# A first attention whose value products run for two blocks together, with a fourth buffer of exponentials

## The chip, the core and the metric
The kernel runs on one core of one Trainium2 chip, in one launch. The metric is the device time of that launch in microseconds (us). Three runs of the kernel before took 1079.73, 1080.01 and 1080.28 us; the median is 1080.01 us.

## What is computed
The program is two layers of a small perceiver over `x` (16 batches of 64 tokens, 128 wide) and a context `ctx_768` (16 batches of 1601 rows, 96 wide). The change touches only the first operation of the first layer, a cross attention of 16 heads of width 8:

```
q = q_tokens @ Wq.T                      # layer-normalised x, 16 x 64 x 128
k = kv_tokens @ Wk.T ; v = kv_tokens @ Wv.T      # context, 16 x 1601 x 96
attn = einsum('bhqd,bhkd->bhqk', q, k) * scale
attn = softmax(attn, axis=-1)
out = einsum('bhqk,bhkd->bhqd', attn, v) ... @ Wo.T
```

All else (a recurrence, an expert layer, a second, quantised attention, a causal attention, a mixture of experts) comes after it and is the same in both kernels.

## The kernel before, in words
The first attention runs as a software pipeline over the 16 batches, written out by hand. A **step** `s` works on three batches at once: it projects keys and values of batch `b0 = s`, finds the largest score of every head and query of batch `b1 = s - 1`, and computes scores, exponentials and value products of batch `b2 = s - 2`. There are 19 steps (`STEPS`). Every step has 13 **blocks** `c` (`NC`): the 1601 context rows are 12 blocks of 128 and one of 65.

In the order in which TensorE meets them within a block (function `xattn0_attend`):

- **scores** (L270): four products of block `c`, two into each of PSUM banks 4 and 5. Each half waits until ScalarE has taken the exponentials of the same half of the block before.
- **keys** (L329, blocks 0 to 3; only 65 columns in block 3) or **value projections** (L340, twelve small products in blocks 4 to 6, three in block 7). ScalarE copies the result out (L413, L423); the next such group waits for that copy, since both use bank 7.
- **largest** (L303): four products on quarters of the array make one unit; VectorE reduces it (L447). The four banks 0 to 3 hold two units, so unit `i` waits for the reduction of unit `i - 2`. Of a batch's 16 units, 12 are spread over blocks 0 to 8 of its step (one each, but two in blocks 2, 5 and 8), and the first four of the next batch stand in blocks 11 and 12, two in each.
- **values** (L284, then L288, eight instructions each): block `c - 1`'s exponentials times the values, as 128x32 tiles in float32, summed over the blocks in bank 6. The last block of a batch follows at the end of block 12.
- in block 9 the **turn** (L360): a transpose of the negated maxima, which waits until VectorE has reduced them (`nm_ready`). Behind it VectorE copies them (L482), then takes the largest absolute value of the next context (L441, 1.80 us), then reduces the units of block 11.
- in block 11 of some steps the **finish** (L378): sixteen instructions that gather two finished batches (the steps with `fin_of(s)`: 4, 6, 8, 10, 12, 14, 16, 17, 18).

ScalarE takes the exponentials of a block in two halves (L405) into one of three buffers `PB`. A buffer is free again when the values of the block that was in it are done (`pv_done`). Each engine executes its instructions in the order of the program.

Of the kernel before, what the change touches and what calls it, by code (L numbers as in the profile page):

```python
# [21 lines left out]
P = 128  # L22
B, T, C = 16, 64, 128
# [3 lines left out]
NC = (KV + P - 1) // P  # L27
H0, D0 = 16, 8
BANK = 512
# [6 lines left out]
def rows_of(c):  # L36

    return min(P, KV - c * P)
# [45 lines left out]
def ln_scalar(k, act, ps):  # L84
    nc, r = k.nc, k.ln_round
    act.wait_ge(k.ln_var, r + 1)
    nc.scalar.activation(k.rstd[:, :], k.rstd[:, :], ACT.Sqrt).then_inc(k.ln_root, 1)
    for half in range(2):
        act.wait_ge(k.ln_turned, 2 * r + half + 1)
        nc.scalar.copy(k.XNT[:, half * BANK:(half + 1) * BANK], ps[:, half, :]).then_inc(k.ln_cols, 1)  # L90
# [95 lines left out]
def xattn0_attend(k, ctx, d):  # L186


    nc = k.nc
    KX, VX, CT, CH, CL, KF, K1, K2 = k.KX, k.VX, k.CT, k.CH, k.CL, k.KF, k.K1, k.K2  # L190
    PB, QC, QD, PS, Qr = k.PB, k.QC, k.QD, k.PS, k.Qr
# [7 lines left out]
    s_full, exp_done, pv_done, po_evac, fin_full, r_ready, fin_done = [sem(x) for x in (  # L199
        "s_full exp_done pv_done po_evac fin_full r_ready fin_done").split()]  # L200
# [7 lines left out]
    with nc.Block() as block:  # L208
# [39 lines left out]
        def _(pe):  # L248
# [26 lines left out]
            def values(b, c):  # L275
                pe.wait_ge(exp_done, 26 * b + 2 * c + 2)
                if c == 0:
                    pe.wait_ge(v_done, 4 * b + 4)
                    if b >= 1:
                        pe.wait_ge(po_evac, b)  # L280
                kv, pb = rows_of(c), PB[(b + c) % 3]
                for j in range(4):
                    at = (c * 4 + j) * VW
                    nc.tensor.matmul(PO[32 * j:32 * j + 32, 0:192], VX[b % 3][0:kv, at:at + 32],  # L284
                                     pb[0:kv, 256 * j:256 * j + 192], start=(c == 0), stop=(c == NC - 1))
                for j in range(4):
                    at = (c * 4 + j) * VW + 25
                    last = nc.tensor.matmul(PO[32 * j:32 * j + 32, 192:256], VX[b % 3][0:kv, at:at + 32],  # L288
                                            pb[0:kv, 256 * j + 192:256 * j + 256], start=False,
                                            stop=(c == NC - 1), skip_group_check=True)  # L290
                last.then_inc(pv_done, 1)

            def largest(b, i):
                jp, hp, n = UNITS[i]
                o, w = KPIECES4[n]
                if i == 0:
                    pe.wait_ge(kx_full, KXN * b + KXN)
                if b > 0 or i >= 2:
                    pe.wait_ge(mx_red, NU * b + i - 1)
                for r in range(2):  # L300
                    for half in range(2):
                        own = slice(32 * (2 * hp + r), 32 * (2 * hp + r) + 32)
                        last = nc.tensor.matmul(PS[64 * half:64 * half + 64, 2 * (i % 2) + r, 0:w],  # L303
                                                QC[own, b, 2 * jp + half, :], KX[b % 3][own, 2 * jp + half, o:o + w],
                                                start=True, stop=True)
                last.then_inc(mx_full, 1)

            for s in range(STEPS):
                b0, b1, b2, b3 = s, s - 1, s - 2, s - 3
                for c in range(NC):  # L310
# [36 lines left out]
                    if b0 < B:  # L347
                        if b0 == 0 and c == min(OWN):
                            pe.wait_ge(q_done, 4)
                        for i in units_at(c, True):  # L350
                            largest(b0, i)
                    if 0 <= b2 < B and c >= 1:
                        values(b2, c - 1)
                    if c == TURN and 0 <= b1 < B:
                        pe.wait_ge(nm_ready, b1 + 1)
# [26 lines left out]
                if 0 <= b2 < B:  # L382
                    values(b2, NC - 1)

        @block.scalar
        def _(act):
            ln_scalar(k, act, PS[:, 0:2, :])
            for j in range(4):
                act.wait_ge(q_full, j + 1)
                if j >= 2:  # L390
                    act.wait_ge(q_done, j - 1)
                nc.scalar.copy(Qr[:, j % 2, :].rearrange("p (a n) -> p a n", a=2),
                               PS[:, 2 * (j % 2) + 2:2 * (j % 2) + 4, :]).then_inc(q_high, 1)
            for s in range(STEPS):
                b0, b2 = s, s - 2
                for c in range(NC):
                    if 0 <= b2 < B:
                        kv = rows_of(c)
                        for half in range(2):
                            act.wait_ge(s_full, 26 * b2 + 2 * c + half + 1)  # L400
                            if half == 0 and 13 * b2 + c >= 3:
                                act.wait_ge(pv_done, 13 * b2 + c - 2)
                            if b2 == 0 and c == 0 and half == 0:
                                act.wait_ge(q_done, 4)
                            nc.scalar.activation(PB[(b2 + c) % 3][0:kv, BANK * half:BANK * half + BANK],  # L405
                                                 PS[0:kv, 4 + half, :], ACT.Exp, scale=scale).then_inc(exp_done, 1)
                    if b0 < B and c in KSLOT:
                        n = KSLOT[c]
                        o, w = KPIECES[n]
                        act.wait_ge(kp_full, 4 * b0 + n + 1)  # L410
                        if b0 >= 1:
                            act.wait_ge(k2_done, 4 * (b0 - 1) + n + 1)
                        nc.scalar.copy(KF[:, o:o + w], PJ[:, 0:w]).then_inc(kf_done, 1)  # L413
                    if b0 < B and c in VSLOT:
                        n = VSLOT[c]
                        act.wait_ge(vp_full, 4 * b0 + n + 1)
                        if b0 >= 3:
                            act.wait_ge(pv_done, NC * (b0 - 2))
                        else:
                            act.wait_ge(v_ones, b0 + 1)  # L420
                        m, kv = (4, P) if n < 3 else (1, rows_of(NC - 1))
                        dst = VX[b0 % 3][0:kv, 16 * VW * n:16 * VW * n + 4 * VW * m]
                        nc.scalar.copy(dst.rearrange("p (x e) -> p x e", e=VW)[:, :, 1:33],  # L423
                                       PJ[0:kv, 0:m * P].rearrange("p (x e) -> p x e", e=32)).then_inc(v_done, 1)
# [165 lines left out]
def project_and_add(k, lhsT, wT):  # L590

    with k.nc.Block() as block:
        @block.tensor
        def _(pe):
            for half in range(2):
                project_tiles(k, lhsT, wT, half)

        @block.vector
        def _(vec):
            add_tiles(k, vec)  # L600
    k.add_round += 1
# [19 lines left out]
def xattn0(k, d):  # L621
    nc = k.nc
    with ExitStack() as ctx:
        def sb(name, shape, dt=F32):
            return ctx.enter_context(nc.sbuf_tensor(name, shape, dt))
        k.QC = sb("QC", [P, B, 4, T], F16)
        k.QD = [sb(f"QD{j}", [P, 2, 4, 2, T], F16) for j in range(2)]
        k.KX = [sb(f"KX{j}", [P, 4, KV], F16) for j in range(3)]
        k.VX = [sb(f"VX{j}", [P, NC * 4 * VW + 24]) for j in range(3)]
        k.CT = [sb(f"CT{j}", [KD, KV]) for j in range(2)]  # L630
        k.CH = [sb(f"CH{j}", [KD, KV], F16) for j in range(2)]
        k.CL = [sb(f"CL{j}", [KD, KV], F16) for j in range(2)]
        k.KF = sb("KF", [P, KV])
        k.K1 = [sb(f"K1_{j}", [P, KV], F16) for j in range(2)]
        k.K2 = [sb(f"K2_{j}", [P, KV], F16) for j in range(2)]
        k.PB = [sb(f"PB{j}", [P, 1024]) for j in range(3)]
        k.WH, k.WL = sb("WH16", [KD, 2 * C], F16), sb("WL16", [KD, 2 * C], F16)
        k.WA = sb("WA", [P, 8])
        k.raw = sb("raw", [P, RAW])[:, :]
        raw_weights(k)  # L640
        k.Qr = k.PB[0][:, :].bitcast(F16).rearrange("p (a n) -> p a n", a=2)
        k.WqT4 = k.PB[1][:, 0:4 * P].rearrange("p (a n) -> p a n", a=4)
        k.lowmask = sb("lowmask", [P, 1])
        k.R = sb("R", [P, 4, 2, T])
        k.MP = sb("MP", [P, 8, 4])
        k.NM = sb("NM", [P, 8])
        k.mrow = sb("mrow", [8, P], F16)
        k.rden = sb("rden", [P, 2 * T])
        k.AT = k.XNT
        k.w_sums, k.w_total = [ctx.enter_context(nc.semaphore(name)) for name in ("w_sums", "w_total")]  # L650
        xattn0_attend(k, ctx, d)
        k.ln_round += 1
        project_and_add(k, k.AT, k.Wo0T[:, :])
# [1336 lines left out]
```

## Time and profile before

| | |
|---|---|
| median of three runs | 1080.01 us |
| the profiled execution | 1079.87 us, span 1078.1 us |
| TensorE matmul busy | 828.6 us (77%) |
| VectorE busy | 698.9 us (65%) |
| ScalarE busy | 533.1 us (49%) |
| mean granted TensorE clock | 0.815 of 2.4 GHz |

The span runs from the first to the last instruction; the launch's own time is 1.77 us more. A busy share says how long an engine's units were in use, not whether the engine sets the pace. The first attention's steps take the first 460 us or so of the span.

### The profile page before, as it was taken

The numbers are of one execution on the slowest core, as the hardware profiler recorded it, in microseconds if no ns is written. First come the engines' busy times: TensorE is split into PE (matmuls) and PEld (weight loads), VectorE is DVE, ScalarE is ACT, GpSimd is POOL, SyncE is SP. The second block draws the span as 40 slices with busy tenths as digits, with TensorE's granted clock in tenths as the row PEclk, the third lists the DMA queues.
The fourth block names the chain that finished last, engine by engine and source line by source line (L and its number), as shares of the span: only waits on it lengthen the run. The fifth ranks groups of instructions, "written<-read, shape, count | busy, mean of one in ns | idle before, by whom it ended". The sixth has DMA issues, their size and how long they took to land. (4 is left out here: it accounts for less than half of the span.)

```text
span 1078.1 us, 24051 instructions
## 1 busy us (share of the span) xinstructions
PE 828.6 (77%) x9741; PEld 522.6 (48%) x9744; DVE 698.9 (65%) x1081; ACT 533.1 (49%) x886; POOL 315.8 (29%) x367
## 2 busy tenths in 40 slices
PE   4579999999999999969785715355669879645697
PEld 1236666656656565532364301113528658423486
DVE  4467777777777777644366459898753343455996
ACT  2237667676666767722300039795625335233343
POOL 5765544444444541000640012223300000000910
PEclk9559999999999999966965755555569989866698
DMA  7322323322322112000000067000000000032000
GB/s 218 94 70 71 86 73 85 82 73 71 93 72 71 48 48 48 3 1 0 1 2 1 0 162 203 0 0 1 0 0 2 1 2 2 1 132 105 1 2 21
DMA packets 17824, 52.39 MB, mean 49 GB/s; under 512 B 4667, under 2 KB 7355, under 8 KB 17083
## 3 DMA queue, kind: packets, MB, share of 16 engines
q1 hardware_dynamic: 17723, 50.95, 17.4%
q8 instruction: 75, 1.23, 0.5%
q14 instruction: 26, 0.21, 0.1%
HBM read 30.70 MB, written 0.52 MB: 29 GB/s over the span
## 5 line engine op out<-in xcount | busy, mean ns | idle before, releaser
L447 DVE TENSOR_REDUCE MP<-PS 128x2 f32<-128x800 f32 (+1 forms) x256 | 244.0, 989 | 105.4 <-PE PS L303 104.7
L405 ACT ACTIVATE PB<-PS 128x512 f32<-128x512 f32 (+1 forms) x416 | 225.6, 594 | 126.7 <-PE PS L270 126.0
L270 PE MATMUL PS<-QD,KX 128*128 128x256 f16 (+1 forms) x832 | 131.8, 277 | 2.0 <-ACT PB L405 0.6
L284 PE MATMUL PS<-PB,VX 128*32 128x192 f32 (+1 forms) x1664 | 110.5, 338 | 0.7 <-ACT PB L405 0.7
L303 PE MATMUL PS<-KX,QC 32*64 32x400 f16 (+1 forms) x1024 | 83.4, 362 | 13.5 <-DVE MP L447 8.6
L519 POOL CAST K<-KF 128x512 f16<-128x512 f32 x64 | 33.1, 518 | 182.2 <-ACT KF L413 181.6
L1078 POOL PARTITION_ALL_REDUCE gall<-gmax x6 | 2.1, 358 | 271.4 <-DVE gmax L1071 188.2
L270 PEld LDWEIGHTS PS<-QD,KX 128*128 128x128 f16 (+1 forms) x832 | 65.4, 99 | 31.6 <-ACT PB L405 8.3
L1149 DVE TENSOR_REDUCE AM<-VS (+1 forms) x32 | 58.2, 1820 | 8.8 <-ACT VS L1220 8.0
L1213 ACT CAST Q<-QI 96x1089 bf16<-96x1089 int8 (+1 forms) x32 | 35.0, 1100 | 56.3 <-DVE QI L1144 55.3
L521 POOL TENSOR_TENSOR K<-KF,K 128x512 f16<-128x512 f32 x64 | 60.6, 947 | 5.1
L288 PE MATMUL PS<-PB,VX 128*32 128x64 f32 (+1 forms) x1664 | 61.5, 219 | 0.0
L288 PEld LDWEIGHTS PS<-PB,VX 128*32 128x32 f32 (+1 forms) x1664 | 54.3, 110 | 13.6
L284 PEld LDWEIGHTS PS<-PB,VX 128*32 128x32 f32 (+1 forms) x1664 | 33.1, 108 | 46.4 <-issue 23.9
L1144 DVE TENSOR_SCALAR QI<-VS,rsc 128x1601 int8 (+3 forms) x48 | 54.2, 1132 | 1.4 <-POOL Q L1178 1.4
L1220 ACT ACTIVATE VS<-PS,pack_all,osc 128x1601 f32 (+1 forms) x32 | 53.8, 1681 | 2.0 <-PE PS L1193 1.9
L1193 PE MATMUL PS<-Q,qd2v 96*128 96x512 bf16 x64 | 24.0, 533 | 38.7 <-POOL Q L1178 19.5
L1391 ACT COPY PT<-PS 128x512 f32<-128x512 f32 x64 | 27.4, 515 | 49.9 <-PE PS L1346 49.9
L512 POOL TENSOR_TENSOR CL<-CT,CH 96x1601 f16<-96x1601 f32 x16 | 51.6, 3228 | 1.3
L303 PEld LDWEIGHTS PS<-KX,QC 32*64 32x64 f16 x1024 | 23.8, 104 | 58.0 <-DVE MP L447 30.3
L1419 DVE TENSOR_REDUCE mxa<-PS 128x1 f32<-128x1601 f32 x16 | 29.2, 1825 | 30.5 <-PE PS L1334 30.5
L1356 PE MATMUL PS<-VS,PT 128*64 128x128 f32 (+1 forms) x832 | 49.0, 275 | 0.0
(312 smaller groups left out, 1743.6 us busy)
## 6 DMA issues: line engine op xcount, KB each, us to landing
KX<-K SPq DMA_DIRECT2D x192, 100.1 KB, 2.4
CT<-in_ctxT SPq DMA_DIRECT2D x16, 600.4 KB, 4.4
VS<-in_ctxT SPq DMA_DIRECT2D x16, 600.4 KB, 5.0
W<-in_W1T SPq DMA_DIRECT2D x1, 2048.0 KB, 9.8
W<-in_W2T SPq DMA_DIRECT2D x1, 2048.0 KB, 13.3
pack_early<-in_pack_early SPq DMA_DIRECT2D x1, 1613.5 KB
raw<-in_pack_raw SPq DMA_DIRECT2D x1, 1152.0 KB, 12.0
lists<-in_lists SPq DMA_DIRECT2D x1, 1024.0 KB, 4.6
```

Source lines behind the costliest of these rows:

```text
L270: last = nc.tensor.matmul(PS[0:rows_of(c), 4 + half, 256 * (j % 2):256 * (j % 2) + 256], KX[b % 3][:, j, c * P:c * P + rows_of(c)], QD[b % ...
L284: nc.tensor.matmul(PO[32 * j:32 * j + 32, 0:192], VX[b % 3][0:kv, at:at + 32], pb[0:kv, 256 * j:256 * j + 192], start=(c == 0), stop=(c == ...
L288: last = nc.tensor.matmul(PO[32 * j:32 * j + 32, 192:256], VX[b % 3][0:kv, at:at + 32], pb[0:kv, 256 * j + 192:256 * j + 256], start=False ...
L303: last = nc.tensor.matmul(PS[64 * half:64 * half + 64, 2 * (i % 2) + r, 0:w], QC[own, b, 2 * jp + half, :], KX[b % 3][own, 2 * jp + half, ...
L405: nc.scalar.activation(PB[(b2 + c) % 3][0:kv, BANK * half:BANK * half + BANK], PS[0:kv, 4 + half, :], ACT.Exp, scale=scale).then_inc(exp_d ...
L447: nc.vector.tensor_reduce(k.MP[:, 4 * jp + 2 * hp:4 * jp + 2 * hp + 2, n], PS[:, 2 * (i % 2):2 * (i % 2) + 2, 0:KPIECES4[n][1]], AX.X, ALU ...
L512: nc.gpsimd.tensor_tensor(CL[b % 2][:, :], CT[b % 2][:, :], CH[b % 2][:, :], ALU.subtract).then_inc(split_done, 1)
L521: nc.gpsimd.tensor_tensor(K2[b % 2][:, o:o + w], KF[:, o:o + w], K1[b % 2][:, o:o + w], ALU.subtract).then_inc(k2_done, 1)
L1144: nc.vector.tensor_scalar(QI[j][0:rows, :], src, k.rsc[0:rows, level:level + 1], None, ALU.mult).then_inc(qi_ready, 1)
L1149: nc.vector.tensor_reduce(k.AM2[:, bass.ds(level * B + b, 1)], V[:, bass.ds(b, 1), 0:KV].rearrange("p b n -> p (b n)"), AX.X, ALU.max, app ...
L1220: nc.scalar.activation(V[:, bass.ds(b, 1), 0:KV].rearrange("p b n -> p (b n)"), src, ACT.Identity, bias=bias, scale=k.osc[:, level:level + 1],
L1356: last = nc.tensor.matmul(ps[half_of(b), 7, 0:P], PT[0:kv, c * P + 64 * (b % 2):c * P + 64 * (b % 2) + 64], k.V[0:kv, b, c * P:(c + 1) * P ...
```

## The change
In steps that have values to compute, TensorE no longer computes the values of block `c - 1` in every block `c >= 1`. In blocks 2, 4, ..., 12 it computes those of blocks `c - 2` and `c - 1` one behind the other; blocks 1, 3, ..., 11 have none. The last block's values stay at the end of block 12. There are four buffers of exponentials, taken in turn over all blocks of all batches, and ScalarE waits for the values of the block four before in place of three before.

```
-                kv, pb = rows_of(c), PB[(b + c) % 3]
+                kv, pb = rows_of(c), PB[(NC * b + c) % 4]
...
-                    if 0 <= b2 < B and c >= 1:
+                    if 0 <= b2 < B and c >= 2 and c % 2 == 0:
+                        values(b2, c - 2)
                         values(b2, c - 1)
...
-                            if half == 0 and 13 * b2 + c >= 3:
-                                act.wait_ge(pv_done, 13 * b2 + c - 2)
+                            if half == 0 and NC * b2 + c >= 4:
+                                act.wait_ge(pv_done, NC * b2 + c - 3)
...
-                            nc.scalar.activation(PB[(b2 + c) % 3][0:kv, BANK * half:BANK * half + BANK],
+                            nc.scalar.activation(PB[(NC * b2 + c) % 4][0:kv, BANK * half:BANK * half + BANK],
...
-        k.PB = [sb(f"PB{j}", [P, 1024]) for j in range(3)]
+        k.PB = [sb(f"PB{j}", [P, 1024]) for j in range(4)]
```

No other engine's order changes, nor the number of any kind of instruction. On TensorE, in step 3, this stands before the change from the three value projections of block 7 to the turn of block 9 (`PB` are the exponentials, `VX` the values, `QD` and `KX` queries and keys of the scores, `QC` the queries of the largest):

```order
L303 MATMUL PS<-KX2,QC 64x400 x4
L284 MATMUL PS<-PB1,VX1 32x192 x4
L288 MATMUL PS<-PB1,VX1 32x64 x4
L270 MATMUL PS<-QD1,KX1 128x256 x4
L303 MATMUL PS<-KX2,QC 64x400 x8
L284 MATMUL PS<-PB2,VX1 32x192 x4
L288 MATMUL PS<-PB2,VX1 32x64 x4
L270 MATMUL PS<-QD1,KX1 128x256 x4
L284 MATMUL PS<-PB0,VX1 32x192 x4
L288 MATMUL PS<-PB0,VX1 32x64 x4
L360 MATMUL PS<-pack_all,NM 8x128
```

And this in the changed kernel, in the same place:

```order
L303 MATMUL PS<-KX2,QC 64x400 x4
L270 MATMUL PS<-QD1,KX1 128x256 x4
L303 MATMUL PS<-KX2,QC 64x400 x8
L284 MATMUL PS<-PB3,VX1 32x192 x4
L288 MATMUL PS<-PB3,VX1 32x64 x4
L284 MATMUL PS<-PB0,VX1 32x192 x4
L288 MATMUL PS<-PB0,VX1 32x64 x4
L270 MATMUL PS<-QD1,KX1 128x256 x4
L361 MATMUL PS<-pack_all,NM 8x128
```

The values of block 6 moved behind the scores and the two largest units of block 8, and those of block 8 moved behind the turn. The second place is the end of the same step, from the scores of block 11 to the first scores of the next batch. Before:

```order
L270 MATMUL PS<-QD1,KX1 128x256 x4
L303 MATMUL PS<-KX0,QC 64x401 x4
L303 MATMUL PS<-KX0,QC 64x400 x4
L284 MATMUL PS<-PB2,VX1 32x192 x4
L288 MATMUL PS<-PB2,VX1 32x64 x4
L270 MATMUL PS<-QD1,KX1 65x256 x4
L303 MATMUL PS<-KX0,QC 64x400 x8
L284 MATMUL PS<-PB0,VX1 32x192 x4
L288 MATMUL PS<-PB0,VX1 32x64 x4
L284 MATMUL PS<-PB1,VX1 32x192 x4
L288 MATMUL PS<-PB1,VX1 32x64 x4
L270 MATMUL PS<-QD0,KX2 128x256 x4
```

In the changed kernel:

```order
L270 MATMUL PS<-QD1,KX1 128x256 x4
L303 MATMUL PS<-KX0,QC 64x401 x4
L303 MATMUL PS<-KX0,QC 64x400 x4
L270 MATMUL PS<-QD1,KX1 65x256 x4
L303 MATMUL PS<-KX0,QC 64x400 x8
L284 MATMUL PS<-PB3,VX1 32x192 x4
L288 MATMUL PS<-PB3,VX1 32x64 x4
L284 MATMUL PS<-PB0,VX1 32x192 x4
L288 MATMUL PS<-PB0,VX1 32x64 x4
L284 MATMUL PS<-PB1,VX1 32x192 x4
L288 MATMUL PS<-PB1,VX1 32x64 x4
L270 MATMUL PS<-QD0,KX2 128x256 x4
```

The values of block 10 moved from between the two pairs of largest units to behind the last of them.

## Rows read from the trace of the kernel before

**Rows 1.** Window of thirteen steps: us; busy PE, PEld, DVE, ACT, POOL; granted clock; DMA
```profile
98.40:421.50 323.10, 314.34 (x4989) 199.89 (x4985) 236.49 (x272) 223.11 (x442) 153.67 (x184) 1.00 0.28 71
```

**Rows 2.** Timeline (start, length, us) of TensorE, blocks 7 to 12 of step 9
```profile
261.62 0.61 PE L270 MATMUL PS<-QD,KX 128*128 128x256 f16 x4
...
262.62 0.53 PE L284 MATMUL PS<-PB,VX 128*32 128x192 f32 x8
...
263.19 0.61 PE L270 MATMUL PS<-QD,KX 128*128 128x256 f16 x4
263.74 0.53 PE L303 MATMUL PS<-KX,QC 32*64 32x400 f16 x8
264.20 0.53 PE L284 MATMUL PS<-PB,VX 128*32 128x192 f32 x8
...
266.32 0.27 PE L360 MATMUL PS<-pack_all,NM 128*8 128x128 f32 x1 [0.36 <-DVE NM L474]
...
268.31 0.53 PE L303 MATMUL PS<-KX,QC 32*64 32x401 f16 x8
...
270.75 0.36 PE L303 MATMUL PS<-KX,QC 32*64 32x400 f16 x4 [0.48 <-DVE MP L447]
271.04 0.53 PE L284 MATMUL PS<-PB,VX 128*32 128x192 f32 x8
...
271.50 0.51 PE L284 MATMUL PS<-PB,VX 65*32 65x192 f32 x8
...
272.05 0.61 PE L270 MATMUL PS<-QD,KX 128*128 128x256 f16 x4
```

**Rows 3.** Timeline of TensorE, start of that step and its block 3
```profile
247.80 0.61 PE L270 MATMUL PS<-QD,KX 128*128 128x256 f16 x4
...
248.99 0.36 PE L303 MATMUL PS<-KX,QC 32*64 32x401 f16 x4
249.29 0.61 PE L270 MATMUL PS<-QD,KX 128*128 128x256 f16 x4
...
253.70 0.61 PE L270 MATMUL PS<-QD,KX 128*128 128x256 f16 x4
...
255.20 0.61 PE L270 MATMUL PS<-QD,KX 128*128 128x256 f16 x4
```

**Rows 4.** Timeline of TensorE, two blocks without values, step 16
```profile
421.50 0.61 PE L270 MATMUL PS<-QD,KX 128*128 128x256 f16 x4
...
422.58 0.88 PE L270 MATMUL PS<-QD,KX 128*128 128x256 f16 x4 [0.18 <-ACT PB L405]
423.39 0.36 PE L303 MATMUL PS<-KX,QC 32*64 32x400 f16 x4
```

**Rows 5.** Timeline of VectorE, blocks 7 to 12 of the step of rows 2
```profile
262.74 0.99 DVE L447 TENSOR_REDUCE MP<-PS 128x2 f32<-128x800 f32 x1 [0.58 <-PE PS L303]
264.15 1.89 DVE L447 TENSOR_REDUCE MP<-PS 128x2 f32<-128x800 f32 x2 [0.42 <-PE PS L303]
...
266.84 1.80 DVE L441 TENSOR_REDUCE AM<-CT 96x1 f32<-96x1601 f32 x1
268.80 3.69 DVE L447 TENSOR_REDUCE MP<-PS 128x2 f32<-128x802 f32 x4 [0.16 <-PE PS L303]
```

**Rows 6.** Timeline of TensorE, block 9 to the end of a step with a finish
```profile
240.76 0.27 PE L360 MATMUL PS<-pack_all,NM 128*8 128x128 f32 x1 [0.36 <-DVE NM L474]
...
243.79 2.05 PE L378 MATMUL PS<-R,pack_early 128*128 128x128 f32 x16
245.68 0.60 PE L270 MATMUL PS<-QD,KX 128*65 128x256 f16 x4
```

**Rows 7.** Timeline of TensorE, step 17 (scores and values alone)
```profile
447.70 0.84 PE L270 MATMUL PS<-QD,KX 128*128 128x256 f16 x4
...
450.17 0.84 PE L270 MATMUL PS<-QD,KX 128*128 128x256 f16 x4
```

**Rows 8.** Timeline of ScalarE, the exponentials of rows 4
```profile
421.93 2.17 ACT L405 ACTIVATE PB<-PS 128x512 f32<-128x512 f32 x4 [1.61 <-PE PS L270]
```

## The prediction
> **What bounds the kernel now.** First the windows view: in thirteen steps of the first attention (323.1 us; one of these steps is 24.25 or 25.56 us long) TensorE is busy 314 us, VectorE 236 and ScalarE 223, at the full granted clock [rows 1]. So TensorE's order is the path, and one has to see where it merely streams and where it waits. For that I read TensorE's timeline start by start, since an end is modelled. In step 9, which has no finish, block 7's scores start at 261.62, its values at 262.62, block 8's scores at 263.19, its two largest units at 263.74, its values at 264.20 [rows 2]. There are three waits left. The turn at 266.32 waits 0.36 us for VectorE's maxima. Block 11's scores are held by exponentials. The last largest unit, at 270.75, waits 0.48 us for a reduction [rows 2]. VectorE's timeline shows why: the reductions of block 8's units end just ahead of the turn, and behind the turn come the absolute maximum (266.84, 1.80 us) and four reductions from 268.80 on [rows 5]. So a step's end is set by a chain that runs turn, absolute maximum, two reductions, last unit, and then whatever TensorE still has to do before the next step's first scores at 272.05 [rows 2].
>
> **What the change gives.** From a block's values to the next scores pass 0.57 us (262.62 to 263.19); from values to values 0.46 (271.04 to 271.50) [rows 2]. The other seams don't differ: from one largest unit to values 0.29 [rows 2], to scores 0.30 [rows 3]. So each pair saves 0.57 - 0.46, about 0.12 us with the hundredths kept. A step gets six more such seams: 0.7 us, and 11.2 us over 16 steps. The 0.46 is seen only where a 65-row block follows. I take it for all, since the seam lies behind a full block; the bounds are 0.46 and 0.57.
>
> The Trainium skill (TensorEngine Tiling (Array Packing), Key Properties) gives a reason for this gain: it says that a change of tiling mode drains the engine, and scores, largest and values are three modes. By that rule alone the time would fall by the 11.2 us; it says nothing of what stood in the place of the moved values.
>
> **What it costs: blocks too short for the exponentials.** Scores of a block need the exponentials of the block before, half by half. In step 16 two blocks stand with no values between them: scores at 421.50, the next only at 422.58 [rows 4], 1.08 us later, and these then take 0.81 us to the next unit (423.39) in place of the 0.55 of a block that runs freely (263.19 to 263.74 [rows 2]), because their second half waits for the second of two exponentials (four of them fill 2.17 us [rows 8]). So without values a block lasts at least 1.08 us, and if it is shorter than that, the next one's scores stretch by about 0.27. In a full step, values leave blocks 1, 3, 5, 7, 9 and 11:
> - Blocks 1 and 5 hold 1.6 us and more of other work (block 0, built like block 1, is 1.49 long without values [rows 3]): free.
> - Block 3 is 1.50 us long, 0.57 of it values [rows 3]. What is left is 0.93. Loss: 0.15 + 0.27 = 0.42 us.
> - Block 7 is left with 1.00 us [rows 2], so block 8's scores start at 1.08, its first unit at 1.08 + 0.81 = 1.89 behind block 7's scores, where it was 2.12. Its reduction starts 0.41 later, at 2.30, when the one before it has ended (262.74 + 0.99, which is 2.11 [rows 5]). The turn stays 2.58 behind the unit: 4.47 for 4.70. Gain 0.23.
> - Block 9 waits at the turn anyway. Block 11: below.
>
> From a step's start to block 7 the three pairs save 0.35, block 3 loses 0.42, and I allow 0.04 for a value projection that now comes just ahead of ScalarE's copy: +0.11.
>
> **What it costs: the step's end.** Behind the turn, before: block 11's units start at 268.31, 1.99 us on; the reductions start 0.49 later (268.80); the last unit 1.95 after that (270.75), then values, values, scores: 0.29 + 0.46 + 0.55 = 1.30. In all 5.73 us [rows 2, 5]. After: turn 0.11, block 10's scores 0.53, two blocks of values 0.46 + 0.57, block 11's scores 0.54 (no longer held): units at 2.22. VectorE has been free since 266.84 + 1.80, which is 2.32 behind the turn, so the reductions follow the units: 2.71, and the last unit starts at 4.66. Behind it now stand three blocks of values: 0.29 + 0.46 + 0.46 + 0.55 = 1.76. Sum 6.42, which is 0.69 more. This is the core of the forecast: the values of block 10 were hidden under a wait for VectorE and are moved behind it (0.46), and those of block 8 are moved into the chain ahead of the reductions (0.23). Block 12's short lead over block 11's exponentials (block 11 keeps 1.0 us) falls under the same wait.
>
> In a step with a finish, 1.89 us of TensorE's work (243.79 to 245.68 [rows 6]) stand between units and cover the reductions, so there is no such wait. From turn to next start it was 240.76 to 247.80, 7.04 us [rows 3, 6]. The values moved past the turn add 0.57; two more seams save 0.23; the free scores of block 11 save 0.23 and the last block's exponentials, now early enough, some 0.09: 0.03 more.
>
> **The sum.** A step without a finish: 0.11 - 0.23 + 0.69 = +0.57 us; there are eight (2, 3, 5, 7, 9, 11, 13, 15): +4.6. With a finish: 0.11 - 0.23 + 0.03 = -0.09; six (4 to 14): -0.5. Step 16 has neither keys nor value projections: odd blocks hold 0.84 us, so each pair up to the turn loses 0.24 + 0.27 - 0.12 = 0.39; three pairs count before the maxima, some +1.1, and 0.3 come back behind the turn, where the last values waited for their exponentials anyway: +0.8. Step 17 has scores and values alone: a pair takes 2.47 us now (447.70 to 450.17 [rows 7]) and then 0.81 + 0.46 + 0.57 for the even block and 1.08 for the odd one, 2.93: five pairs +2.3, less the 0.57 of one block's values that move behind the finish into the wait for the last exponentials: +1.7. In all 4.6 - 0.5 + 0.8 + 1.7 = +6.6 us, on the profiled 1079.87 that is 1086.5; the median is 0.14 above, so **1086.6 us**. The fourth buffer costs nothing: ScalarE's wait on values four blocks back is met at least one block earlier everywhere, and it gives nothing by itself.
>
> **Rivals.**
> - Drains alone (0.08): the waits that I add fall into ones that TensorE would have had anyhow, and 96 seams of 0.12 remain: 1080.0 - 11.2 = 1068.8 us, faster. For it speaks that the seam is in the rows; against it that the gaps of 1.08 and of 0.48 us are too. It decides if the last unit of a step without a finish starts no later than 4.43 behind the turn and block 4's scores come 0.93 behind block 3's.
> - A draw (0.07): the seams save as forecast, but at the step's end the reductions start when VectorE is free, 2.3 behind the turn, and TensorE's queue lets scores pass sooner than I add up. Without the 0.69 in eight steps: 1086.6 - 5.5 = 1081.1 us.
> - No shorter seam between full blocks (0.05): 0.57 stays. Then 11.2 us are not saved where TensorE streams; about the same on top: 1097 us.
> - Forecast (0.80): short blocks and the end of the step outweigh the seams.
>
> **How the numbers follow.** A change under 0.2%, 2.2 us, can't be told from none here. The forecast's own range takes 0.15 us of error in each of 16 steps (2.4 us), one more at steps 16 and 17, and some for the granted clock in the stages behind, where it is not full: 1082.5 to 1090.5. I reach down into the draw and a little toward the third rival: 1081 to 1091.5. Faster: the first rival and an edge of the second, 0.09. Within 0.2%: most of the draw and the low edge of the forecast, 0.08. Slower: 0.83.
>
> **What would show it.** In the changed profile: values to values 0.46 us with 128 rows; block 4's scores 1.08 us behind block 3's and the next work 0.72 behind those; the turn 0.1 us earlier in the step; the last unit of block 12 about 4.66 us behind the turn, and a new idle time ahead of the unit before it; steps of 24.8 and 25.5 us for 24.25 and 25.56; TensorE's busy time lower, its idle time higher. VectorE's and ScalarE's busy times should not move. I am wrong if TensorE's granted clock falls within the steps, if values run slower back to back, or if the reductions start earlier than 2.7 us behind the turn.

## The result

The changed kernel takes 1089.18 us (median of 5 runs, 1085.11 to 1094.31) against 1079.73 us (median of 5, 1077.66 to 1080.28) of the kernel before on the same chip: the ratio is 1.0089, 95% interval 1.0069 to 1.0110. It is slower by 0.7 to 1.1%. The forecast was 1086.6 us, with a range of 1081.0 to 1091.5. The profiled execution is the longest of the five: 1094.31 us, span 1092.5 us.

The windows view of the same thirteen steps (3 to 15) of the changed kernel, columns as in [rows 1]:

```profile
100.40:428.40 328.00, 313.11 (x4988) 192.96 (x4984) 237.21 (x271) 221.89 (x442) 152.55 (x184) 1.00 0.28 70
```

TensorE is busy 313.1 us in 328.0, where it was 314.3 in 323.1 [rows 1]: it works 1.2 us less and idles 6.1 us more. VectorE's and ScalarE's busy times hardly move. The granted clock is full in both.

TensorE's timeline of the same stretch of step 9 that [rows 2] shows, now with the order of the change:

```profile
265.77 0.61 PE L270 MATMUL PS<-QD,KX 128*128 128x256 f16 x4
...
266.85 0.88 PE L270 MATMUL PS<-QD,KX 128*128 128x256 f16 x4
267.66 0.64 PE L303 MATMUL PS<-KX,QC 32*64 32x400 f16 x8
268.23 0.53 PE L284 MATMUL PS<-PB,VX 128*32 128x192 f32 x8
...
268.69 0.51 PE L284 MATMUL PS<-PB,VX 128*32 128x192 f32 x8
...
269.25 0.61 PE L270 MATMUL PS<-QD,KX 128*128 128x256 f16 x4
270.25 0.27 PE L361 MATMUL PS<-pack_all,NM 128*8 128x128 f32 x1 [0.39 <-DVE NM L475]
270.36 0.85 PE L270 MATMUL PS<-QD,KX 128*128 128x256 f16 x4
271.14 0.53 PE L284 MATMUL PS<-PB,VX 128*32 128x192 f32 x8
...
272.15 0.61 PE L270 MATMUL PS<-QD,KX 128*128 128x256 f16 x4
272.69 0.53 PE L303 MATMUL PS<-KX,QC 32*64 32x401 f16 x8
273.23 0.90 PE L270 MATMUL PS<-QD,KX 128*65 128x256 f16 x4
274.23 0.36 PE L303 MATMUL PS<-KX,QC 32*64 32x400 f16 x4
275.12 0.36 PE L303 MATMUL PS<-KX,QC 32*64 32x400 f16 x4 [0.54 <-DVE MP L448]
275.42 0.53 PE L284 MATMUL PS<-PB,VX 128*32 128x192 f32 x8
...
276.87 0.61 PE L270 MATMUL PS<-QD,KX 128*128 128x256 f16 x4
```

Read the starts. Values to values takes 0.46 us (268.23 to 268.69), between two full blocks. Block 8's scores start 1.08 behind block 7's (265.77 to 266.85) and hold the array 0.81 until the units. The turn comes 4.48 behind block 7's scores, 4.70 before. Behind the turn, the last unit starts 4.87 later (4.43 before) and the next step 1.75 after that (1.30 before). Turn to next step is 6.62 us for 5.73.

VectorE's timeline of the changed kernel at the same place, the counterpart of [rows 5]:

```profile
266.89 0.99 DVE L448 TENSOR_REDUCE MP<-PS 128x2 f32<-128x800 f32 x1 [0.91 <-PE PS L303]
268.08 1.89 DVE L448 TENSOR_REDUCE MP<-PS 128x2 f32<-128x800 f32 x2 [0.19 <-PE PS L303]
...
270.76 1.80 DVE L442 TENSOR_REDUCE AM<-CT 96x1 f32<-96x1601 f32 x1
273.18 3.69 DVE L448 TENSOR_REDUCE MP<-PS 128x2 f32<-128x802 f32 x4 [0.61 <-PE PS L303]
```

VectorE now waits 0.61 us for TensorE's units ahead of the four reductions, 0.16 before [rows 5]. The reductions start 2.93 behind the turn, 2.48 before.

A full step is measured from turn to turn. Turns of three steps of the changed kernel:

```profile
244.68 0.27 PE L361 MATMUL PS<-pack_all,NM 128*8 128x128 f32 x1 [0.39 <-DVE NM L475]
...
295.19 0.27 PE L361 MATMUL PS<-pack_all,NM 128*8 128x128 f32 x1 [0.39 <-DVE NM L475]
```

With the turn at 270.25 between them, the steps are 25.57 us (the end of a step with a finish) and 24.94. Before, 240.76 to 266.32 is 25.56, and 24.25 without a finish. So a step without a finish costs 0.70 us more and one with a finish the same. This holds in every full step of the profile, to 0.01 us.

### The profile page after: what moved, and what is told of

The parts are those of the page before. It is cut to its first block and busy times, and to the rows that moved or that the text cites. A ratio compares the mean times of both kernels' runs of the same rounds, so it can differ in the third digit from the quotient of the medians.

```text
span 1092.5 us, 24050 instructions
## 1 busy us (share of the span) xinstructions
PE 835.8 (77%) x9741; PEld 518.6 (47%) x9744; DVE 697.4 (64%) x1081; ACT 531.8 (49%) x886; POOL 313.8 (29%) x367
## 5 line engine op out<-in xcount | busy, mean ns | idle before, releaser
L270 PE MATMUL PS<-QD,KX 128*128 128x256 f16 (+1 forms) x832 | 139.4, 279 | 9.8 <-ACT PB L406 3.1
L284 PE MATMUL PS<-PB,VX 128*32 128x192 f32 (+1 forms) x1664 | 101.1, 334 | 0.0
L303 PE MATMUL PS<-KX,QC 32*64 32x400 f16 (+1 forms) x1024 | 85.6, 366 | 14.9 <-DVE MP L448 9.1
L270 PEld LDWEIGHTS PS<-QD,KX 128*128 128x128 f16 (+1 forms) x832 | 61.9, 100 | 62.3 <-ACT PB L406 46.7
L288 PEld LDWEIGHTS PS<-PB,VX 128*32 128x32 f32 (+1 forms) x1664 | 54.4, 111 | 13.8
L1335 PE MATMUL PS<-Q,U 128*64 128x512 bf16 (+1 forms) x384 | 40.6, 365 | 10.1 <-ACT PRB L1385 7.8
```

Source lines behind the costliest of these rows:

```text
L270: last = nc.tensor.matmul(PS[0:rows_of(c), 4 + half, 256 * (j % 2):256 * (j % 2) + 256], KX[b % 3][:, j, c * P:c * P + rows_of(c)], QD[b % ...
```

## The experiments

All are built from the changed kernel unless said otherwise. Step lengths are those from turn to turn in the profile, first of a step without a finish, then of one with; they agree to 0.01 or 0.02 us within a kernel while the clock is full, so one execution tells them apart. A total time spreads over several us, and it is given only where there are six runs or more.

**The fourth buffer alone.** Values after every block again, four buffers kept.

```
-                    if 0 <= b2 < B and c >= 2 and c % 2 == 0:
-                        values(b2, c - 2)
-                        values(b2, c - 1)
+                    if 0 <= b2 < B and c >= 1:
+                        values(b2, c - 1)
```

(The kernel as run takes the same order from a table, as the three below that move single blocks do.)

> The fourth buffer and its wait alone, values after every block as before. My theory: a buffer is always free in time, so the steps stay 24.25 us without a finish and 25.56 with one. Rival (ScalarE was held by its buffers before, and the fourth gives something by itself): shorter steps than these.

24.25 and 25.56 us. Three turns of it:

```profile
240.50 0.27 PE L362 MATMUL PS<-pack_all,NM 128*8 128x128 f32 x1 [0.36 <-DVE NM L476]
266.06 0.27 PE L362 MATMUL PS<-pack_all,NM 128*8 128x128 f32 x1 [0.36 <-DVE NM L476]
290.31 0.27 PE L362 MATMUL PS<-pack_all,NM 128*8 128x128 f32 x1 [0.36 <-DVE NM L476]
```

The buffer gives nothing by itself and costs nothing.

**The changed order with three buffers.**

```
-                kv, pb = rows_of(c), PB[(NC * b + c) % 4]
+                kv, pb = rows_of(c), PB[(NC * b + c) % 3]
...
-                            if half == 0 and NC * b2 + c >= 4:
-                                act.wait_ge(pv_done, NC * b2 + c - 3)
+                            if half == 0 and NC * b2 + c >= 3:
+                                act.wait_ge(pv_done, NC * b2 + c - 2)
...
-        k.PB = [sb(f"PB{j}", [P, 1024]) for j in range(4)]
+        k.PB = [sb(f"PB{j}", [P, 1024]) for j in range(3)]
```

> The changed order with three buffers. My theory: the values three blocks back are never awaited either, so the steps stay as in the changed kernel, 24.95 us without a finish and 25.56 with one. Rival (the order needs the fourth buffer): ScalarE waits for values in the odd blocks, steps longer by some 0.5 us and more.

24.95 and 25.56 us, as with four. The pairing doesn't need the buffer either.

**Block 10's values back in block 11.** In a table of which values each block computes:

```
-  11: (), 12: (10, 11)
+  11: (10,), 12: (11,)
```

> The changed kernel, but block 10's values stand in block 11 again, so that only two blocks of values follow the last largest unit. My theory (the step's end is a chain over VectorE, and what stands behind the last unit is added to it): a step without a finish loses 0.46 us, 24.95 to 24.49; one with a finish, where there is no such wait, gains a seam, 25.56 to 25.68. Rival (only the number of short blocks and seams counts): both kinds of step get 0.12 longer, 25.07 and 25.68.

24.50 and 25.82 us for 24.95 and 25.56. The step's end, TensorE's timeline of this kernel:

```profile
272.82 0.36 PE L305 MATMUL PS<-KX,QC 32*64 32x400 f16 x4
273.65 0.36 PE L305 MATMUL PS<-KX,QC 32*64 32x400 f16 x4 [0.47 <-DVE MP L449]
273.94 0.53 PE L286 MATMUL PS<-PB,VX 128*32 128x192 f32 x8
...
274.41 0.51 PE L286 MATMUL PS<-PB,VX 65*32 65x192 f32 x8
...
274.96 0.28 PE L272 MATMUL PS<-QD,KX 128*128 128x256 f16 x1
```

The last unit starts 4.88 behind the turn (268.77), as in the changed kernel, and the next step 1.31 after it for 1.75. That is the one block of values and nothing else: the chain over VectorE sets the end, and what stands behind the last unit is added to it. The step with a finish rose by 0.26, not by the 0.12 of the seam. I had left out that the last values have to wait for their exponentials there again, as they did before the change: the two blocks of values of block 12 take 1.13 us in that step, 1.02 where nothing is awaited (273.94 to 274.96).

**Block 8's values back ahead of the turn.**

```
-  9: (), 10: (8, 9)
+  9: (8,), 10: (9,)
```

> The changed kernel, but block 8's values stand in block 9, ahead of the turn. My theory: they nearly fit under the wait for the turn (0.55 us of it now), which comes 0.13 later, and the reductions behind it start 0.23 earlier: 24.95 to 24.85 without a finish, 25.56 to 25.47 with one. Rival (the reductions behind the turn start when VectorE is free, whatever TensorE does): only the later turn counts, 25.08.

24.60 and 25.22 us, 0.35 less in both kinds, where 0.10 and 0.09 were expected. (Two steps in which the clock fell are longer; the last section has them.) TensorE's timeline of it:

```profile
265.89 0.61 PE L272 MATMUL PS<-QD,KX 128*128 128x256 f16 x4
266.43 0.53 PE L286 MATMUL PS<-PB,VX 128*32 128x192 f32 x8
...
267.01 0.27 PE L362 MATMUL PS<-pack_all,NM 128*8 128x128 f32 x1
267.12 0.74 PE L272 MATMUL PS<-QD,KX 128*128 128x256 f16 x4
267.79 0.53 PE L286 MATMUL PS<-PB,VX 128*32 128x192 f32 x8
...
268.36 0.71 PE L272 MATMUL PS<-QD,KX 128*128 128x256 f16 x4
269.00 0.53 PE L305 MATMUL PS<-KX,QC 32*64 32x401 f16 x8
```

The values fit under the wait for the turn: scores to turn is 1.12 us with them and was 1.00 without. Block 11's units start 1.99 behind the turn; in the changed kernel it is 2.44 (270.25 to 272.69). I had counted on 2.22 there. What is more is the stretch of block 10's scores: 0.78 in the changed kernel (270.36 to 271.14), 0.53 before. They wait for block 9's exponentials, since block 9 without values is short as well. ScalarE's timeline of the changed kernel shows its two exponentials and block 10's in one unbroken row, as in [rows 8]:

```profile
269.68 2.18 ACT L406 ACTIVATE PB<-PS 128x512 f32<-128x512 f32 x4 [1.27 <-PE PS L270]
```

The rival falls: where TensorE's units come does decide.

**Blocks 2 and 3 apart again.**

```
-  3: (), 4: (2, 3)
+  3: (2,), 4: (3,)
```

> The changed kernel, but the values of blocks 2 and 3 are apart again, in blocks 3 and 4. My theory (block 3 without values is shorter than the exponentials that the next scores wait for): 0.42 us come back and a seam of 0.12 is paid, so both kinds of step get 0.30 shorter, 24.65 and 25.26 us. Rival (the loss there is taken up by the wait at the turn, which VectorE sets): 24.95 and 25.56 as before, or 0.12 longer.

24.66 and 25.28 us, 0.29 less in both, as expected; the rival falls. In the changed kernel this is the place, TensorE's timeline from block 3's scores to block 4's first value projection:

```profile
282.64 0.61 PE L270 MATMUL PS<-QD,KX 128*128 128x256 f16 x4
...
283.73 0.88 PE L270 MATMUL PS<-QD,KX 128*128 128x256 f16 x4
284.44 0.22 PE L340 MATMUL PS<-WH,CH 96*128 96x128 f16 x1
```

1.09 and 0.71 us, forecast as 1.08 and 0.72.

**The changed order in steps 3 to 15 alone.** Steps 2, 16 and 17 as before the change.

```
...
+        if 3 <= s < B:
+            return (c - 2, c - 1) if c % 2 == 0 else ()
+        return (c - 1,)
```

> The changed order in steps 3 to 15 alone; steps 2, 16 and 17 as before the change. My theory: these three steps hold the part of the loss that the full steps don't explain. The turn of step 2 comes 26.9 us behind that of step 1 (28.0 in the changed kernel), since TensorE's full clock is granted as early as before; the steps stay 24.95 and 25.56; from the turn of step 15 to that of step 16 it is 20.42 + 0.89 = 21.3 us for 22.27; the attention ends some 5.5 us later than before for 8.1, and the time is about 1085. Rival (the clock's release has nothing to do with step 2's order, and the end of the attention is set by VectorE's weights): 28.0 again, and the attention ends 8 us later.

Step 1's turn to step 2's is 26.66 us (28.02 in the changed kernel, 26.85 before), the full steps are 24.94 and 25.56, step 15's turn to step 16's is 21.31. From step 1's turn to the first addition behind the attention it takes 4.1 us more than before; the changed kernel takes 8.1 more. These are -0.2 up to step 2's turn, +3.9 to that of step 15 (step 2's end, which stays as before, I had counted with the others), +0.9 to that of step 16 and -0.5 behind it, which I had not allowed for; expected were 5.5 in all, and the rival's 8 did not come. The time is 1085.87 us (6 runs) against 1079.78 (11 runs), ratio 1.0055, interval 1.0040 to 1.0069; expected was about 1085. So some 4 us of the loss in the attention go with steps 2, 16 and 17, three of sixteen; 1.4 of them lie ahead of step 2's turn, where the clock has a part.

The windows view shows step 2 in the kernel before and in the changed one (first before, columns as in [rows 1]):

```profile
66.00:82.00 16.00, 13.46 (x118) 6.05 (x118) 10.21 (x11) 6.26 (x13) 7.69 (x8) 0.61 0.16 41
```

```profile
66.00:82.00 16.00, 13.46 (x97) 5.54 (x96) 9.48 (x10) 5.53 (x11) 7.41 (x7) 0.50 0.16 41
```

The granted clock was still at half (1.2 GHz) in the changed kernel, and 97 matmuls took as long as 118 did. Its full clock came 4 us later. In the six kernels whose step 2 has values in block 1 (the one before, the fourth buffer alone, this one, and the three below) the full clock comes 12.4 to 13.6 us behind step 1's turn; in four of the five whose step 2 is paired, 16.0 to 17.0, in the fifth 8.8. One profile of each can't tell how much of that is the order and how much chance.

**A late start of what follows.** The kernel before, and behind its first attention four more reductions on VectorE whose result nobody reads.

```
             vec.wait_ge(absd, B)
+            for late in range(4):
+                k.v.step(nc.vector.tensor_reduce(k.MP[0:KD, 0, 0:1], CT[0][:, :], AX.X, ALU.max,
+                                                 apply_absolute_value=True))
```

> The kernel before, with four more reductions of the context on VectorE behind the first attention (1.80 us each, done one by one, results not used), so that everything behind it starts about 7.3 us later and is otherwise the same. Theory A (the stages behind an attention that ends later run as before): 1079.7 + 7.3 = 1087.0 us, spread as before, some 2 us. Theory B (where the later stages fall against TensorE's clock matters): the total is off that by several us, or spreads over 5 us and more as the changed kernel did.

1088.6 us (6 runs, 1085.31 to 1090.93) against 1079.97 (17 runs, 1077.67 to 1084.21); ratio 1.0080, interval 1.0055 to 1.0105. In its profiled execution the first addition comes 7.9 us later than in the kernel before, and everything behind it keeps 7.8 us to the end: theory A, in this execution. Over all runs the rise is 8.6 and the spread 5.6 us, but the kernel before spread over 6.5 too, so the spread speaks for neither theory. A total time of these kernels is uncertain by some us whatever is changed; the late start as such costs no more than itself.

**Only the pairs that are covered.** From step 3 to 15: block 0's values wait for block 2, block 4's for block 6, and in steps with a finish block 10's for block 12.

```
...
+        if 3 <= s < B and c in (1, 5):
+            return ()
+        if 3 <= s < B and c in (2, 6):
+            return (c - 2, c - 1)
+        if s < B and fin_of(s) is not None and c in (11, 12):
+            return () if c == 11 else (10, 11)
+        return (c - 1,)
```

> From step 3 to 15 values wait one block only where other work covers it: those of block 0 in block 2, of block 4 in block 6, and those of block 10 in block 12 in steps with a finish; all else as before. My theory: a pair saves its seam, 0.23 us a step, and the last one 0.12 and the 0.09 for which the last values waited: 24.02 us without a finish, 25.13 with one, in all 4.2 us less than before. Rival (the seam is given back at the turn, which VectorE sets): 24.25 and 25.35.

23.99 and 25.05 us for 24.25 and 25.56 before; 1076.7 us (12 runs, 1074.64 to 1078.81) against 1079.97, ratio 0.9966, interval 0.9953 to 0.9979. From step 2's turn to step 15's it takes some 5 us less than before, of which 3.3 are left in the total. The seam is real, and it isn't given back at the turn.

**And the wait filled.** As the last, and in steps without a finish block 11's values stand between the last two largest units.

```
+        if s < B and fin_of(s) is None and c == 12:
+            return ()
...
                        for i in units_at(c, True):
                            largest(b0, i)
+                            if i == 2 and b2 >= 0 and fin_of(s) is None:
+                                values(b2, 11)
```

> As covered_pairs, and in steps without a finish the values of block 11 stand between the last two largest units, in the 0.48 us in which TensorE waited for a reduction. My theory (what stands behind the last unit is added to the step, what stands before it is hidden): 24.02 - 0.44 = 23.58 us without a finish, 25.13 with one, in all some 7.5 us less than before, about 1072 us. Rival (the last unit comes later by as much): 24.02 again or more.

23.58 and 25.05 us; 1072.63 us (6 runs, 1071.49 to 1076.89) against 1079.97, ratio 0.9941, interval 0.9918 to 0.9964. It is faster than the kernel before and than the changed one. TensorE's timeline of it at a step's end:

```profile
264.42 0.36 PE L316 MATMUL PS<-KX,QC 32*64 32x400 f16 x4
264.71 0.53 PE L297 MATMUL PS<-PB,VX 128*32 128x192 f32 x8
...
265.28 0.36 PE L316 MATMUL PS<-KX,QC 32*64 32x400 f16 x4
265.57 0.53 PE L297 MATMUL PS<-PB,VX 65*32 65x192 f32 x8
...
266.15 0.50 PE L283 MATMUL PS<-QD,KX 128*128 128x256 f16 x3
```

The wait of 0.48 us ahead of the last unit [rows 2] is gone, and the next step starts 0.87 behind the unit for 1.30.

## Why the prediction was right, and where it was off

The direction and the mechanism held, and the size within the range; the nearness of the sum is in part luck, as its terms show. Step by step:

- **The seam.** Forecast 0.46 us from values to values with full blocks: measured 0.46. The two covered variants show it as time gained. So the third rival (no shorter seam) is out by its premise, and the first (seams alone) by what it left out: the new waits are in the profile beside the seams, and both of its signs failed (last unit 4.87 behind the turn, not 4.43 or less; block 4's scores 1.09 behind block 3's, not 0.93). The Trainium skill's rule that a change of tiling mode drains the engine (TensorEngine Tiling (Array Packing), Key Properties) fits the shorter seam of 0.46 for 0.57. No run shows that a drain is what takes the difference.
- **The draw.** The second rival had the reductions start when VectorE is free, 2.3 behind the turn. They start 2.93 behind it, after a wait of 0.61 us for TensorE's units. It is out.
- **Block 3.** Forecast 0.42 lost, less the seam 0.12: taking the pair apart gave 0.29.
- **Block 7.** Turn 4.47 behind its scores: measured 4.48.
- **"Block 9 waits at the turn anyway."** This step failed. The wait covers block 9 itself, but the turn comes only 1.00 behind block 9's scores and block 10's scores 1.11 behind them. That is no shorter than the 1.08 of the rule, yet they stretch nearly as it says, 0.78 for 0.53. It is 0.2 us more behind the turn: last unit 4.87 behind it, forecast 4.66; turn to next step 6.62, forecast 6.42, and with a finish 7.25 (244.68 to 251.93), forecast 7.07. Ahead of the turn 0.08 us more were saved than forecast: step 9 starts at 251.93 and its turn comes 18.32 later, 18.52 before, where I had reckoned 18.40; the 0.04 allowed for a value projection were not needed. Together that makes a step without a finish +0.70 for +0.57, and one with a finish 0.00 for -0.09. Block 8's move costs more than forecast: undoing it gave 0.35 us in each step, not 0.10.
- **What stands behind the last unit.** Forecast 1.76, measured 1.75; undoing it gave 0.45 of the 0.46.
- **Steps 16 and 17.** A pair of blocks in step 17 was forecast at 2.93. TensorE's timeline of the changed kernel there, the counterpart of [rows 7]:

```profile
457.34 0.61 PE L270 MATMUL PS<-QD,KX 128*128 128x256 f16 x4
458.42 0.88 PE L270 MATMUL PS<-QD,KX 128*128 128x256 f16 x4 [0.47 <-ACT PB L406]
459.23 0.53 PE L284 MATMUL PS<-PB,VX 128*32 128x192 f32 x8
...
460.25 0.61 PE L270 MATMUL PS<-QD,KX 128*128 128x256 f16 x4
```

2.91 us (457.34 to 460.25).

- **The sum.** From step 1's turn to the first addition behind the attention the changed kernel took 410.04 us and the one before 401.91: +8.1, forecast +6.6. Of it, step 1's turn to step 2's is 1.2 (forecast -0.1; the full clock came late there, and the prediction had no term for that), the thirteen full steps from turn 2 to turn 15 are 4.9 (seven times 0.70; forecast 3.5 by its terms), turn 15 to turn 16 is 1.9 (forecast 1.8), and the rest 0.2 (forecast 1.4). The last is small in part because the clock had fallen to half by 464.3 us in the kernel before, over the last work ahead of that addition at 467.69, and only by 475.3 in the changed one, with its addition at 475.77: VectorE waits 2.63 us for the projection there before, 1.88 in the changed kernel. So misses of +1.3 and +1.4 us were partly made up by one of -1.2, which is luck. The profiled execution is another 6.3 us later at its end, all behind the attention. The median is 9.45 us above the one before, 1.3 more than the attention accounts for.
- **The fourth buffer.** Forecast free and useless: so it is, from both sides.

**What stays open.** How much of the 1.2 us at step 2 is the order. And the share of the stages behind. In the profiled execution of the changed kernel VectorE's instructions there come 8.1 us later than before at the first addition, 12.6 at 535 us of the kernel before, 10.8 at 560, 11.7 at 636, 12.7 at 811 and 14.4 from 861 us to the end. So 2.7 of the 6.3 us are lost up to 560 us, where the granted clock stood at half for longer. The windows view of that stretch, from the first addition to the same instruction of VectorE (a product, L922 before and L923 in the changed kernel), before and then changed:

```profile
467.69:560.20 92.51, 73.26 (x568) 32.94 (x569) 49.35 (x72) 23.30 (x20) 30.40 (x32) 0.74 0.00 1
```

```profile
475.77:571.02 95.25, 77.80 (x568) 35.18 (x569) 46.90 (x71) 23.30 (x20) 29.65 (x32) 0.70 0.00 1
```

The late start moved the same stages by 7.8 to 7.9 us throughout, and the fourth buffer alone left them as they were to 0.1. In each of the eight kernels with another order of the values, the two that are faster in total included, the stages behind the first addition take longer than before, by 0.6 to 6.4 us. In all eight the stretch at half clock that begins 24 to 28 us behind that addition lasts 20.5 us, in the other three 17.1. These are one execution each, and no run shows why.

## What to carry to other kernels

Putting like work together saves the seams between kinds of work, but it moves work out of places where it may have been the cover for a wait: first find, for each item moved, which wait starts or ends at its old place, then move only those that leave none. Where two engines hand two halves of a buffer back and forth, a block has a shortest length. Here it is 1.08 us: 0.43 from the scores' start to that of their first exponential, about 0.60 for that exponential, and the rest to the next scores [rows 4, 8]. It was met at every block left with less other work, and the stretch of the next scores came also behind a block that waited for something else. And what follows the last item of a chain over another engine was paid in full (0.45 of 0.46 us), so fill the wait ahead of that item first.

## What the runs showed of the hardware

The granted clock can fall in the middle of full steps. In the kernel with block 8's values ahead of the turn two of the thirteen full steps were 26.20 us for 24.60. The windows view of one place, three stretches in a row:

```profile
165.80:169.20 3.40, 2.61 (x31) 1.05 (x34) 3.24 (x4) 2.16 (x4) 0.00 (x0) 1.00 0.52 132
169.20:172.60 3.40, 3.40 (x53) 2.25 (x42) 1.55 (x3) 0.59 (x2) 0.00 (x0) 0.50 0.21 54
172.60:176.00 3.40, 3.40 (x25) 1.36 (x23) 1.95 (x2) 3.22 (x8) 2.03 (x3) 1.00 0.00 0
```

TensorE was busy 2.61 of 3.40 us, in the step's end with its waits for reductions, then it ran at 1.2 GHz for 3.4 us although it was busy throughout, and at 2.4 GHz again. Each fall cost 1.6 us, more than twice what the change costs in a step. The other kernels have waits of the same kind at a step's end, and no fall in the full steps of their profiled executions, one each. Whether the waits brought it on was not tried.
